# Selective scan of a graph network: the product with the rows of B on GpSimd instead of VectorE

## The chip, the cores and the metric

The kernel runs on one core of a Trainium2 chip. The metric is the device time of one execution in microseconds (us); smaller is better. The engines are named as in the profile: PE (TensorE, matmuls), DVE (VectorE), ACT (ScalarE), POOL (GpSimd), SP (SyncE, which issues most of the transfers).

## The reference, cut to what matters

The whole program is a graph neural network of several branches over 3125 nodes with 256 features. The change is in one of them, a selective scan (Mamba) over the nodes in an order by degree. With 256 channels and 16 states the reference computes

```
dA  = exp(dt[:, :, None] * A)                      # node, channel, state
dBx = (dt * xc)[:, :, None] * Bm[:, None, :]
def step(h, t):
    dA_t, dBx_t, C_t = t
    h = dA_t * h + dBx_t
    return (h, h @ C_t)
_, y = lax.scan(step, zeros((256, 16)), (dA, dBx, Cm))
```

For each channel and each state s this is a linear recurrence over the 3125 nodes (padded to NP = 3200): h[n] = dA[n] * h[n-1] + u[n] * B[s, n], with u = dt * xc; and y[n] is the sum over the 16 states of h[n] * C[s, n].

## The kernel before, in words

The branch is the function `mamba`. Its channels lie on the 128 partitions, in two halves (`ct` = 0 and 1), and the 3200 nodes lie along a row of each partition. The phases ahead of the loop leave two tiles in SBUF, `dt` and `u` (both 128 x 2 x 3200, f32), and in device memory `dbc`, whose rows are dt's factors, the 16 rows of B and the 16 rows of C.

The loop that the change touches is in the phases `mamb0` and `mamb1`, one for each half, one behind the other, each with a barrier of all engines around it. In each half there are S = 16 states, and for each state s:

- SP loads a row of B and a row of C, each spread over all 128 partitions (a 128 x 3200 tile, 1600 KB), into a ring of three tiles `bc` (L2078). The rows come in the order B0, C0, B1, C1 and so on; row q goes into tile q % 3. Before it loads row q, SP waits until the product that used row q - 3 is done: the semaphore `s_x` for a row of B, `s_hc` for a row of C. SP's queue is in order, so a row that waits holds back those behind it.
- ACT makes `dA` = exp(dt * A[s]) (L2086). There is one `dA` tile, so the exponential of state s waits for the scan of s - 1 (`s_h`).
- DVE makes st[s % 2] = u * B (L2098), after a wait on the row's load and on PE having read what was in that tile two states before (`s_y`). Then it scans: hs = recurrence over dA and st (L2101). Then it multiplies with C: st[s % 2] = hs * C (L2104). All three are instructions over 128 x 3200 elements in f32.
- PE adds st[s % 2] into `acc` in PSUM by 14 matmuls with the identity, which is the sum over states (L2113), and counts `s_y`.

At the end of a half ACT copies `acc` into `yT` (L2089). GpSimd has no work in these two phases. Elsewhere in the program GpSimd fills constants, issues plain and indirect transfers (gathers and scatters of node rows, L1791, L1927, L2523).

Another stage is needed to read the prediction. In the attention's preparation DVE runs L1392, which subtracts a tile of flags from a tile of scores (128 x 3200, both in SBUF) and takes the maximum of the row, while GpSimd issues at L1791 the 25 indirect transfers that sort the rows of x; these read the row numbers from the SBUF tile `g_rank`. L1927 is a gather by the same tile in the stage behind the scan.

The semaphore waits of the three DVE instructions of a state stand in this order:

```
dve.wait_ge(s_bc[B % RING3], ...)      # the row of B has landed
dve.wait_ge(s_y, s - 1)                # PE has read st[s % 2]
... product with B ... inc s_x
dve.wait_ge(s_x, s + 1); dve.wait_ge(s_dA, s + 1)
... scan ... inc s_h
dve.wait_ge(s_h, s + 1); dve.wait_ge(s_bc[C % RING3], ...)
... product with C ... inc s_hc
```

Of the kernel before, what the change touches and what calls it, by code (L numbers as in the profile page):

```python
# [5 lines left out]
ALU, ACT, AX = mybir.AluOpType, mybir.ActivationFunctionType, mybir.AxisListType  # L6
P = 128
# [3 lines left out]
NP = T * P  # L11
E = 100000
C = -(-E // P)
# [960 lines left out]
def nodes(a):  # L974

    return a.rearrange("(t p) f -> p t f", p=P)


def row(a):

    return a.partition_broadcast(P)
# [973 lines left out]
def mamba(nc, g, raw_dram, z_dram, conv_w, conv_b, x_w, dt_w, dt_b, A_log, D_par, out_w, ym_dram):  # L1955

    S, R, K = 16, 16, 4
    dbc_dram = nc.dram_tensor("dbc", (R + 2 * S, NP), F32).ap()
    xc_dram = nc.dram_tensor("conv_x", (2, P, NP), F32).ap()
    with Phase(nc, "mam") as top:  # L1960
# [13 lines left out]
        u = top.sb("u", [P, 2, NP])  # L1974
        with Phase(nc, "mama") as ph:
            xsT = ph.sb("xsT", [P, 2, NP])
            raw = ph.sb("raw", [P, 2, K - 1 + NP])
            with Phase(nc, "mamac") as pp:
                s_in, s_v, s_c = pp.sems("in", "v", "c")
                block = pp.block()  # L1980

                @block.vector
                def _(dve):
                    v = Tick(s_v, dve)
                    v(nc.vector.memset(raw[:, :, 0:K - 1], 0.0))
                    for k in range(2):
                        dve.wait_ge(s_in, 16 * (k + 1))
                        v(nc.vector.tensor_scalar(xsT[:, k, :], raw[:, k, 0:NP], cw[:, k, 0:1], None, ALU.mult))
                        for c in range(1, K):
                            ins = nc.vector.scalar_tensor_tensor(xsT[:, k, :], raw[:, k, c:c + NP], cw[:, k, c:c + 1],  # L1990
                                                                 xsT[:, k, :], ALU.mult, ALU.add)
                            v(ins)
                        dve.sem_inc(s_c, 1)
# [13 lines left out]
            with Phase(nc, "mamad") as pp:  # L2007
                dbc = pp.sb("dbc", [R + 2 * S, NP])
                s_st = pp.sem("st")
                with Phase(nc, "mamae") as pq:  # L2010
                    s_st = pq.sem("st")
                    block = pq.block()
# [8 lines left out]
                with Phase(nc, "mamag") as pq:  # L2021
                    s_st = pq.sem("st")
                    block = pq.block()
# [8 lines left out]
            with Phase(nc, "mamas") as pp:  # L2032

                s_v, s_a, s_b = pp.sems("v", "a", "b")
                block = pp.block()
# [18 lines left out]
        with Phase(nc, "mamb") as mid:  # L2054
            yT = mid.sb("yT", [P, 2, NP])
            for ct in range(2):
                with Phase(nc, f"mamb{ct}") as ph:
                    ident = g.ident
                    RING3 = 3
                    bc = [ph.sb(f"bc{u}", [P, NP]) for u in range(RING3)]  # L2060
                    dA = ph.sb("dA", [P, NP])
                    st = [ph.sb(f"st{k}", [P, NP]) for k in range(2)]
                    hs = ph.sb("hs", [P, NP])
                    acc = ph.ps("acc", [P, NP])
                    s_dA, s_x, s_h, s_hc, s_y = ph.sems("dA", "x", "h", "hc", "y")
                    s_bc = ph.sems(*(f"bc{u}" for u in range(RING3)))
                    block = ph.block()

                    @block.sync
                    def _(sp):  # L2070
                        for q in range(2 * S):
                            before = q - RING3
                            if before >= 0 and before % 2 == 0:
                                sp.wait_ge(s_x, before // 2 + 1)
                            if before >= 0 and before % 2 == 1:
                                sp.wait_ge(s_hc, before // 2 + 1)
                            at = R + (q % 2) * S + q // 2
                            sp.dma_start(bc[q % RING3][:, :],  # L2078
                                         row(dbc_dram[at:at + 1, :].rearrange("o n -> (o n)"))).then_inc(s_bc[q % RING3], 16)

                    @block.scalar
                    def _(act):
                        for s in range(S):
                            if s:
                                act.wait_ge(s_h, s)
                            nc.scalar.activation(dA[:, :], dt[:, ct, :], ACT.Exp, scale=A[:, ct, s:s + 1]).then_inc(s_dA, 1)  # L2086
                        act.wait_ge(s_y, S)
                        for a, b in BANKS:
                            nc.scalar.copy(yT[:, ct, a:b], acc[:, a:b])  # L2089

                    @block.vector
                    def _(dve):
                        for s in range(S):
                            B, C, k = 2 * s, 2 * s + 1, s % 2
                            dve.wait_ge(s_bc[B % RING3], 16 * (B // RING3 + 1))
                            if s > 1:
                                dve.wait_ge(s_y, s - 1)
                            nc.vector.tensor_tensor(st[k][:, :], u[:, ct, :], bc[B % RING3][:, :], ALU.mult).then_inc(s_x, 1)  # L2098
                            dve.wait_ge(s_x, s + 1)
                            dve.wait_ge(s_dA, s + 1)  # L2100
                            nc.vector.tensor_tensor_scan(hs[:, :], dA[:, :], st[k][:, :], 0.0, ALU.mult, ALU.add).then_inc(s_h, 1)  # L2101
                            dve.wait_ge(s_h, s + 1)
                            dve.wait_ge(s_bc[C % RING3], 16 * (C // RING3 + 1))
                            nc.vector.tensor_tensor(st[k][:, :], hs[:, :], bc[C % RING3][:, :], ALU.mult).then_inc(s_hc, 1)  # L2104

                    @block.tensor
                    def _(pe):
                        for a, b in BANKS:
                            nc.tensor.matmul(acc[:, a:b], g.zeros[:, 0:P], g.zeros[:, 0:b - a], start=True, stop=False)
                        for s in range(S):  # L2110
                            pe.wait_ge(s_hc, s + 1)
                            for a, b in BANKS:
                                last = nc.tensor.matmul(acc[:, a:b], ident[:, :], st[s % 2][:, a:b], start=False, stop=s == S - 1)  # L2113
                            last.then_inc(s_y, 1)
            with Phase(nc, "mamo") as ph:

                xc = ph.sb("xc", [P, 2, NP])
                z = u
                out = dt
                outv = out[:, :, :].rearrange("p k n -> p (k n)").rearrange("p (t d) -> p t d", d=D)  # L2120
                mm = [ph.ps(f"mm{k}", [P, BANK]) for k in range(2)]
                s_in, s_v, s_r, s_m, s_e, s_st = ph.sems("in", "v", "r", "m", "e", "st")
                pairs = [range(a, min(a + 2, T)) for a in range(0, T, 2)]
                block = ph.block()

                @block.sync
                def _(sp):
                    sp.dma_start(xc[:, :, :], xc_dram.rearrange("k p n -> p k n")).then_inc(s_in, 16)
                    sp.dma_start(z[:, :, :], z_dram.rearrange("k p n -> p k n")).then_inc(s_in, 16)
                    sp.wait_ge(s_e, len(pairs))  # L2130
                    sp.dma_start(nodes(ym_dram), outv).then_inc(s_st, 16)
                    sp.wait_ge(s_st, 16)

                @block.vector
                def _(dve):
                    v = Tick(s_v, dve)
                    dve.wait_ge(s_in, 32)
                    for k in range(2):
                        v(nc.vector.scalar_tensor_tensor(yT[:, k, :], xc[:, k, :], cols[:, 2, k:k + 1], yT[:, k, :], ALU.mult, ALU.add))
                        v(nc.vector.tensor_tensor(yT[:, k, :], yT[:, k, :], z[:, k, :], ALU.mult))  # L2140
                    dve.sem_inc(s_r, 1)

                @block.tensor
                def _(pe):
                    pe.wait_ge(s_r, 1)
                    for q, pr in enumerate(pairs):
                        if q > 1:
                            pe.wait_ge(s_e, q - 1)
                        for n, t in enumerate(pr):
                            for k in range(2):  # L2150
                                last = nc.tensor.matmul(mm[q % 2][:, n * D:(n + 1) * D], yT[:, k, t * P:(t + 1) * P], outT[:, k, :],
                                                        start=k == 0, stop=k == 1)
                        last.then_inc(s_m, 1)

                @block.scalar
                def _(act):
                    for q, pr in enumerate(pairs):
                        act.wait_ge(s_m, q + 1)
                        nc.scalar.copy(outv[:, pr[0]:pr[-1] + 1, :].rearrange("p t d -> p (t d)"), mm[q % 2][:, 0:len(pr) * D]).then_inc(s_e, 1)
# [1051 lines left out]
```

## Time and profile before

| what | value |
|---|---|
| time, median of 3 runs | 7294.37 us (7288.66 to 7294.43) |
| the profiled execution | 7285.24 us |
| its span, first to last instruction | 7283.2 us |
| DVE busy | 4073.0 us, 56% of the span |
| PE busy | 4336.7 us, 60% |
| ACT busy | 1805.0 us, 25% |
| POOL busy | 2119.8 us, 29% |
| mean granted clock of PE, share of full speed | 0.795 |

A busy share is a mean over a program of many stages with different limits. The loop of the change is about 470 us of the span, from 2545 to 3020 us after its start, or the slices 15 to 17 of the 40 into which the page divides the span (a slice is 182 us).

### The profile page before, as it was taken

What the parts mean: (1) busy time and instruction counts of PE and PEld (TensorE: products, weight loads), DVE (VectorE), ACT (ScalarE), POOL (GpSimd) and SP (SyncE); (2) the same over time, 40 slices, a digit from 0 to 9 for tenths busy, and PEclk for the clock granted to TensorE, in tenths of its full rate; (3) what the DMA queues carried; (4) which work ended last, traced back from release to release, by engine and by line L of the source; (5) the groups of instructions that cost most, each with busy time, mean ns of one, the idle gap of its engine ahead of it and who ended that gap; (6) DMA issues with size and microseconds to landing.
All of it is one profiled execution on the core that took longest, in us unless ns stands there. A gap on an engine that the chain in (4) does not pass through costs nothing. (4 is left out here: it accounts for less than half of the span.)

```text
span 7283.2 us, 88155 instructions
## 1 busy us (share of the span) xinstructions
PE 4336.7 (60%) x19066; PEld 2341.2 (32%) x19067; DVE 4073.0 (56%) x6157; ACT 1805.0 (25%) x2723; POOL 2119.8 (29%) x2216
## 2 busy tenths in 40 slices
PE   4888376233997155435785677666776555520683
PEld 2454375111443022234442334333443222210221
DVE  8986276598997598623442334323342122229994
ACT  1475011013884322123430111101111000010452
POOL 0000000400000000010027777577776777710000
PEclk9999587666998577778897899878997666765896
DMA  1471675434664265422556677666676555543443
GB/s 38 153 235 40 217 251 179 137 116 130 180 180 135 79 248 216 162 87 70 186 204 182 202 228 230 203 189 206 223 236 178 159 160 161 162 138 104 149 135 106
DMA packets 502480, 1200.79 MB, mean 165 GB/s; under 512 B 65596, under 2 KB 295153, under 8 KB 481614
## 3 DMA queue, kind: packets, MB, share of 16 engines
q1 hardware_dynamic: 331018, 596.59, 25.0%
q0 software_dynamic: 141200, 464.73, 21.4%
q10 hardware_dynamic: 30180, 138.53, 5.2%
q8 instruction: 34, 0.56, 0.0%
q14 instruction: 48, 0.39, 0.0%
HBM read 924.95 MB, written 274.66 MB: 165 GB/s over the span
## 5 line engine op out<-in xcount | busy, mean ns | idle before, releaser
L2523 POOL DMA_INDIRECT rel1s_rows<-rel_table,rel1s_at x672 | 646.4, 962 | 242.7 <-issue 195.9
L2523 POOL DMA_INDIRECT rel0s_rows<-rel_table,rel0s_at x672 | 647.1, 963 | 217.9 <-issue 197.8
L2523 POOL DMA_INDIRECT rel2s_rows<-rel_table,rel2s_at x672 | 638.2, 950 | 240.6 <-issue 202.3
L2655 PE MATMUL rel2s_acc<-rel2s_rows,rel2s_hot 128*128 x764 | 398.1, 537 | 426.5 <-SPq L2511 418.4
L1653 PE MATMUL gatx_acc<-gatx_w,gatx_feat 128*65 128x400 f32 x1600 | 541.0, 501 | 24.9 <-DVE gatx_w L1545 24.9
L1927 POOL DMA_INDIRECT mixa_y<-y_sorted,g_rank x25 | 23.7, 949 | 1541.8 <-PEq L78 1534.5
L2655 PE MATMUL rel0s_acc<-rel0s_rows,rel0s_hot 128*128 x764 | 312.6, 432 | 264.9 <-SPq L2511 261.2
L2655 PE MATMUL rel1s_acc<-rel1s_rows,rel1s_hot 128*128 x764 | 311.8, 432 | 259.4 <-SPq L2511 257.4
L2113 PE MATMUL mamb_acc<-mamb_st,g_ident 128*128 128x512 f32 (+1 forms) x448 | 258.7, 745 | 206.9 <-DVE mamb_st L2104 206.9
L1545 DVE SCALAR_TENSOR_TENSOR gatx_w<-gatx_w,gatx_adj 128x1600 f32<-128x1600 f32 x200 | 363.6, 1819 | 0.5 <-ACT gatx_w L1601 0.5
L1392 DVE CUSTOM_DVE_ANT_0 gatm_junk<-gatm_srow,gatm_gone 128x3200 bf16<-128x3200 f32 x100 | 343.5, 3489 | 33.8 <-DMA gatm_srow<-gat_scores 29.5
L1653 PE MATMUL latx_acc<-latx_w,latx_feat 128*65 128x400 f32 x800 | 290.8, 507 | 101.7 <-DVE latx_w L1545 101.7
L1653 PEld LDWEIGHTS gatx_acc<-gatx_w,gatx_feat 128*65 128x65 f32 x1600 | 221.1, 138 | 341.5 <-issue 315.1
L438 PE MATMUL adj_acc<-adj_high,adj_low 128*128 x1196 | 274.0, 354 | 63.4 <-DVE adj_high L395 55.6
L2655 PEld LDWEIGHTS rel2s_acc<-rel2s_rows,rel2s_hot 128*128 x764 | 99.5, 130 | 625.6 <-issue 610.6
L395 DVE TENSOR_TENSOR adj_high<-adj_num,adj_mine 128x1600 f16 x299 | 294.9, 986 | 0.0
L2658 PE MATMUL rel2s_acc<-rel2s_rows,rel2s_hot 128*128 x764 | 278.9, 365 | 0.0
L2540 DVE COPY rel2s_at<-g_rows x168 | 29.4, 175 | 378.2 <-SPq L2511 374.9
L876 PE MATMUL agg_acc<-agg_split,agg_strip 128*128 128x192 bf16 (+1 forms) x2500 | 234.4, 251 | 0.1
L2658 PE MATMUL rel0s_acc<-rel0s_rows,rel0s_hot 128*128 x764 | 231.8, 303 | 0.0
L2658 PE MATMUL rel1s_acc<-rel1s_rows,rel1s_hot 128*128 x764 | 230.7, 302 | 0.0
L2113 PEld LDWEIGHTS mamb_acc<-mamb_st,g_ident 128*128 128x128 f32 x448 | 112.3, 259 | 354.1 <-DVE mamb_st L2104 213.8
(609 smaller groups left out, 9383.9 us busy)
## 6 DMA issues: line engine op xcount, KB each, us to landing
mamb_bc<-dbc SPq DMA_DIRECT2D x64, 1600.0 KB, 6.6
agg_strip<-strips SPq DMA_DIRECT2D x100, 800.0 KB, 5.9
gatx_adj<-adj SPq DMA_DIRECT2D x200, 400.0 KB, 3.0
adj<-adj_counts SPq DMA_DIRECT2D x25, 1600.0 KB, 7.1
latx_adj<-adj SPq DMA_DIRECT2D x100, 400.0 KB, 3.1
rel_table<-rel0p_prod POOLq DMA_DIRECT2D x25, 1536.0 KB, 6.3
rel_table<-rel0s_prod ACTq DMA_DIRECT2D x25, 1536.0 KB, 6.5
rel_table<-rel1s_prod ACTq DMA_DIRECT2D x25, 1536.0 KB, 6.4
```

The source lines that it names most:

```text
L395: nc.vector.tensor_tensor(slot_of(high, slot).rearrange("p a k n q -> p (a k) n q"), num1[:, :, :].unsqueeze(1).to_broadcast([P, Q // 2, W ...
L438: last = nc.tensor.matmul(bank[:, 0:W16], low[:, bass.ds(slot, 1), :, i].rearrange("p a n -> p (a n)"), high[:, bass.ds(slot, 1), i // 2, ...
L876: last = nc.tensor.matmul(acc[u][:, 0:W], strip[u][:, s * P:(s + 1) * P], split[:, s, :], start=False, stop=False)
L1392: last = nc.vector.tensor_tensor_reduce(out=junk[:, h, :], in0=srow[:, h, :], in1=gone[u][:, :], scale=1.0, scalar=-3e38, op0=ALU.subtract ...
L1545: nc.vector.scalar_tensor_tensor(w[u][:, :, :], w[u][:, :, :], 1.0, adj[u][:, :].unsqueeze(1).to_broadcast([P, 2, J]), ALU.min, ALU.mult). ...
L1653: last = nc.tensor.matmul(acc[k][h][:, a, 0:J // 2], feat[u][:, h * 65:(h + 1) * 65], w[u][:, h, a * (J // 2):(a + 1) * (J // 2)], start=F ...
L1927: pool.indirect_dma_start(buf[:, t, :], None, table, at).then_inc(s_m, 16)
L2113: last = nc.tensor.matmul(acc[:, a:b], ident[:, :], st[s % 2][:, a:b], start=False, stop=s == S - 1)
L2523: pool.indirect_dma_start(rows[:, u, k, :], None, table, bass.IndirectOffsetOnAxis(ap=at[:, n:n + 1], axis=0)).then_inc(s_in[u], 16)
L2540: nc.vector.tensor_copy(at[:, bass.ds(dve.snap(slot * B), B)], g.rows[:, bass.ds(chunk, B)]).then_inc(s_at, 1)
L2655: one = nc.tensor.matmul(acc[a][:, :], to, row[:, 0:2 * D], start=fresh and k == 0, stop=False)
L2658: last = nc.tensor.matmul(acc[a][:, D:2 * D], to, row[:, 2 * D:3 * D], start=False, stop=False)
```

## The change: what it does

The product u * B goes from DVE to GpSimd. The tile `hs` is gone; `st` becomes a ring of three tiles, so that GpSimd may be up to two states ahead. DVE scans in place (st = recurrence over dA and st) and multiplies with C in place. GpSimd waits for the row of B and, from the fourth state on, for PE having read the tile three states before. The order of SP's loads and its waits are unchanged in the text; `s_x` is now counted by GpSimd. PE reads st[s % 3].

```diff
-                    st = [ph.sb(f"st{k}", [P, NP]) for k in range(2)]
-                    hs = ph.sb("hs", [P, NP])
+                    st = [ph.sb(f"st{k}", [P, NP]) for k in range(RING3)]
...
                     @block.vector
                     def _(dve):
                         for s in range(S):
-                            B, C, k = 2 * s, 2 * s + 1, s % 2
-                            dve.wait_ge(s_bc[B % RING3], 16 * (B // RING3 + 1))
-                            if s > 1:
-                                dve.wait_ge(s_y, s - 1)
-                            nc.vector.tensor_tensor(st[k][:, :], u[:, ct, :], bc[B % RING3][:, :], ALU.mult).then_inc(s_x, 1)
+                            C, k = 2 * s + 1, s % RING3
                             dve.wait_ge(s_x, s + 1)
                             dve.wait_ge(s_dA, s + 1)
-                            nc.vector.tensor_tensor_scan(hs[:, :], dA[:, :], st[k][:, :], 0.0, ALU.mult, ALU.add).then_inc(s_h, 1)
+                            nc.vector.tensor_tensor_scan(st[k][:, :], dA[:, :], st[k][:, :], 0.0, ALU.mult, ALU.add).then_inc(s_h, 1)
                             dve.wait_ge(s_h, s + 1)
                             dve.wait_ge(s_bc[C % RING3], 16 * (C // RING3 + 1))
-                            nc.vector.tensor_tensor(st[k][:, :], hs[:, :], bc[C % RING3][:, :], ALU.mult).then_inc(s_hc, 1)
+                            nc.vector.tensor_tensor(st[k][:, :], st[k][:, :], bc[C % RING3][:, :], ALU.mult).then_inc(s_hc, 1)
+
+                    @block.gpsimd
+                    def _(pool):
+                        for s in range(S):
+                            B, k = 2 * s, s % RING3
+                            pool.wait_ge(s_bc[B % RING3], 16 * (B // RING3 + 1))
+                            if s >= RING3:
+                                pool.wait_ge(s_y, s - RING3 + 1)
+                            nc.gpsimd.tensor_tensor(st[k][:, :], u[:, ct, :], bc[B % RING3][:, :], ALU.mult).then_inc(s_x, 1)
...
-                                last = nc.tensor.matmul(acc[:, a:b], ident[:, :], st[s % 2][:, a:b], start=False, stop=s == S - 1)
+                                last = nc.tensor.matmul(acc[:, a:b], ident[:, :], st[s % RING3][:, a:b], start=False, stop=s == S - 1)
```

## Rows read from the trace of the kernel before

**Rows 1.** The page: busy time of engines, and busy tenths in 40 slices.
```profile
PE 4336.7 (60%) x19066; PEld 2341.2 (32%) x19067; DVE 4073.0 (56%) x6157; ACT 1805.0 (25%) x2723; POOL 2119.8 (29%) x2216
...
DVE  8986276598997598623442334323342122229994
...
POOL 0000000400000000010027777577776777710000
```

**Rows 2.** Groups by line, 2550 to 3030 us: busy us, mean ns | idle before, releaser.
```profile
L2113 PE MATMUL mamb_acc<-mamb_st,g_ident 128*128 128x512 f32 x384 | 251.6, 824 | 206.9 <-DVE mamb_st L2104 206.9
L2101 DVE TENSOR_TENSOR_SCAN mamb_hs<-mamb_dA,mamb_st 128x3200 f32<-128x3200 f32 x32 | 218.4, 6825 | 1.1
...
L2104 DVE TENSOR_TENSOR mamb_st<-mamb_hs,mamb_bc 128x3200 f32<-128x3200 f32 x32 | 111.7, 3491 | 1.1
L2098 DVE TENSOR_TENSOR mamb_st<-mam_u,mamb_bc 128x3200 f32<-128x3200 f32 x32 | 111.5, 3485 | 26.1 <-DMA mamb_bc<-dbc 26.1
L2086 ACT ACTIVATE mamb_dA<-mam_dt,mam_A 128x3200 f32<-128x3200 f32 x31 | 91.8, 2962 | 332.3 <-DVE mamb_hs L2101 332.1 <-PEq L78 0.3
L2113 PE MATMUL mamb_acc<-mamb_st,g_ident 128*128 128x128 f32 x64 | 12.3, 274 | 0.0
```

**Rows 3.** Timeline of one state of the loop: start us, duration us, engine, line.
```profile
2580.15 3.48 DVE L2098 TENSOR_TENSOR mamb_st<-mam_u,mamb_bc 128x3200 f32<-128x3200 f32 x1
...
2583.67 6.83 DVE L2101 TENSOR_TENSOR_SCAN mamb_hs<-mamb_dA,mamb_st 128x3200 f32<-128x3200 f32 x1
...
2590.53 3.49 DVE L2104 TENSOR_TENSOR mamb_st<-mamb_hs,mamb_bc 128x3200 f32<-128x3200 f32 x1
2590.53 2.96 ACT L2086 ACTIVATE mamb_dA<-mam_dt,mam_A 128x3200 f32<-128x3200 f32 x1 [10.83 <-DVE mamb_hs L2101]
2593.93 3.48 DVE L2098 TENSOR_TENSOR mamb_st<-mam_u,mamb_bc 128x3200 f32<-128x3200 f32 x1
```

**Rows 4.** POOL's own plain instructions, groups by line over the whole span.
```profile
L122 POOL IOTA const_num<- 128x3200 int32 x1 | 2.8, 2785 | 0.0
...
L121 POOL CAST g_ident<-g_ident 128x128 bf16<-128x128 f32 x1 | 0.3, 284 | 0.1
...
L113 POOL MEMSET g_ident<- 128x128 f32 x1 | 0.2, 204 | 0.3 <-POOLq L3194 0.3
```

**Rows 5.** Timeline of POOL in the stage of L1392: two of nine issues.
```profile
1389.57 3.08 POOL L1791 DMA_INDIRECT sorted_x<-gati_side_buf,g_rank  x1 [0.30 <-issue]
1392.96 3.10 POOL L1791 DMA_INDIRECT sorted_x<-gati_side_buf,g_rank  x1 [0.31 <-issue]
```

**Rows 6.** Timeline of DVE in the same microseconds.
```profile
1388.33 3.49 DVE L1392 CUSTOM_DVE_ANT_0 gatm_junk<-gatm_srow,gatm_gone 128x3200 bf16<-128x3200 f32 x1
...
1391.74 3.49 DVE L1392 CUSTOM_DVE_ANT_0 gatm_junk<-gatm_srow,gatm_gone 128x3200 bf16<-128x3200 f32 x1
...
1395.15 3.49 DVE L1392 CUSTOM_DVE_ANT_0 gatm_junk<-gatm_srow,gatm_gone 128x3200 bf16<-128x3200 f32 x1
```

**Rows 7.** Instructions of lines L1791 and L1927: duration ns min/median/max, first and last start.
```profile
L1791 POOL DMA_INDIRECT sorted_x<-gati_side_buf,g_rank x25: 2387/3108/3908, 1383.2 to 1467.5; - x25
...
L1927 POOL DMA_INDIRECT mixa_y<-y_sorted,g_rank x25: 942/946/1006, 3094.2 to 3124.3; - x25
```

**Rows 8.** Timeline of a handover from POOL to DVE, 73 to 76 us.
```profile
73.32 2.13 POOL L416 IOTA adj_numi<- 128x800 int32 x1 [62.16 <-POOLq L78]
...
75.48 0.58 DVE L374 CAST adj_num<-adj_numi 128x800 f16<-128x800 int32 x1 [2.04 <-POOL adj_numi L416]
```

**Rows 9.** The tile of the loaded rows: time from issue to landing of its transfers.
```profile
DMA to landing us min/median/max: 6.0/6.6/14.1
```

**Rows 10.** Waits of SP's queue, 2550 to 3030 us: us in total, times, longest us.
```profile
SPq L2078 <- DVE mamb_st L2104: 281.3, 28, 10.1
SPq L2078 <- DVE mamb_st L2098: 104.2, 30, 9.2
```

## The prediction

> **What bounds the kernel now.** I read the page first, then the change's own stage, then, because the change puts two engines side by side that never meet in that stage, a stage where they do meet. In the page [rows 1] DVE is busy 56% of the span, which says little by itself; the slices say more. POOL stands at 0 in the slices that hold lines L2098 to L2113 (15 to 17 of 40), and DVE at 9, 8 and 6 (the last also holds the next stage's start). So GpSimd is free there and VectorE full: the edit has a bottleneck to work on.
>
> The groups of that stage [rows 2] give the loop's content: 32 scans of 6.825 us, 32 products with C of 3.491 us and 32 products with B of 3.485 us, with idle time in front only of the two first products (26.1 us in total, a DMA). ACT works 2.962 us per state and waits 332 us for the scan; PE needs 251.6 + 12.3 us for 32 states, 8.2 us each. Neither is near the loop's period. That period is seen in the timeline of two states [rows 3]: the product with B starts at 2580.15 and the next one at 2593.93, so 13.78 us, with the three DVE instructions back to back: 2580.15, 2583.67, 2590.53, 2593.93. In those distances a scan takes 6.86 us and a product with C 3.40, together 10.26; the product with B takes the remaining 3.52. VectorE alone sets the time of this stage, 32 x 13.78 = 441 us of the span.
>
> **The change, part by part.** Removed from DVE: 32 products with B, 3.52 us each, so at the very best 32 x 3.52 = 113 us.
>
> Added to POOL: 32 products of the same form, 128 x 3200 in f32 with two inputs. The trace has no two-input arithmetic on POOL, so I bound its price P. From below: an IOTA of 128 x 3200, which reads nothing, takes 2.785 us [rows 4]. What an input costs is seen between a MEMSET of 128 x 128 (0.204 us) and a CAST of 128 x 128 (0.284 us) [rows 4]: 80 ns for 128 elements, 0.625 ns each. Two inputs of 3200 elements on top of the IOTA are 2.785 + 2 x 2.0 = 6.79 us, my value for P. From above: if the second input cost a whole further one-input pass (2.785 + 2.0 = 4.79 us), P would be 9.57 us. The value is nearest to the rows for plain walks in a row of elements, as the product's is. The Trainium skill's GPSIMD Engine Reference, section 3.1, has an f32 tensor_tensor add of 2048 elements at 4.497 us; scaled to 3200 that is an estimate of 7.03 us, by which the time below would be 8 us longer; no run here shows it.
>
> Now what lies beside what. If POOL's product ran freely beside DVE, P would be hidden. The trace shows what happens to POOL beside a DVE instruction with two SBUF inputs. At L1392 DVE subtracts one SBUF tile from another and takes the maximum, 3200 elements in 3.49 us, back to back, while POOL issues the scatters of L1791 [rows 5, 6]. The POOL instruction that starts at 1389.57 lasts 3.08 us and ends at 1392.65, 0.91 us after DVE went to its next instruction at 1391.74; the next starts at 1392.96 and ends at 1396.06, 0.91 after DVE's 1395.15. The nine issues that begin in the 28 us around them all end 0.9 us after a DVE instruction. A gather of as many rows by the same index tile, in a stage where DVE is idle, takes 0.946 us in the median, against 3.108 here [rows 7]; one is a scatter and the other a gather, but ends tied to DVE's speak for waiting. So POOL stood still until the DVE instruction ended and did its 0.9 us of work then. DVE itself lost nothing (3.49 us at 3200 elements, as in rows 2), because that work is short.
>
> The scan (dA and st) and the product with C (st and bc) are also DVE instructions with two SBUF inputs, and POOL's product reads two SBUF tiles for its whole length. I therefore take POOL's product and the two DVE instructions as excluding each other. The Trainium skill's page SBUF — State Buffer, section Who interferes with whom, says the same as a rule: a DVE instruction with two SBUF inputs contends with a GpSimd instruction that reads SBUF, and the second to start blocks until the first is through. It speaks against the change: by it the product is not hidden, without it most of it is (first rival); the trace agrees, with the 0.91 us after each DVE end.
>
> Sum of a state then: 10.26 (scan and C on DVE) + 6.79 (POOL) + two handovers. One from POOL to DVE is seen at 75.48, 0.03 us after the IOTA's end at 73.32 + 2.13 [rows 8]; I take 0.03 for the other way too. 10.26 + 6.79 + 0.06 = 17.11 us against 13.78: 3.33 us more per state, 32 x 3.33 = 107 us. Who gets in first does not matter: whether POOL slips in between scan and C or after C, each state pays all three in turn, and no state has a moment in which neither side can work: the row of B for state s can be loaded once the product with C of s-2 is done and lands 6.6 us later [rows 9], while DVE alone needs 10.26 for the state between.
>
> What else the edit moves. SP: the wait that frees a row of B now looks at POOL's product; behind it in SP's queue stands the next row. SP already waits 281.3 us for the product with C and 104.2 for that with B [rows 10], and a row has over 17 us to land; cost nothing; without that slack it would be 6.6 us once. That ring is also why "two states ahead" is only the length of the tile ring: B(s) arrives after C(s-2). PE: st(s-3) must be summed before POOL overwrites it; 8.2 us of PE against a period of 17.1; nothing. ACT: exp starts at the scan's end (2590.53) and takes 2.96; its cover shrinks from 6.92 us (C and B) to C's 3.40 plus POOL's turn; still enough by 0.44 us alone. In place: the scan and the product with C keep their shapes and inputs; nothing. First use of the product on POOL: the CAST, IOTA and MEMSET of rows 4 show no long first instance; nothing, bounded by one P. Start of each half: the first product waits for the same DMA, and its P is in the 32.
>
> Total: the profiled execution took 7285.2 us (span 7283.2); 7285.2 + 107 = 7392. The median of the runs shown is 9.1 us above that execution, so I expect 7401 as a median.
>
> **Rivals.** (a) No exclusion: POOL runs beside DVE. For it: what POOL was held up by at L1391-1392 is issuing DMAs, not arithmetic. Then the loop is set by B: C(s-2) done, 0.03 to SP, 6.6 to landing, 6.79 on POOL, 0.03, scan 6.86, C 3.40 = 23.71 us for two states, 11.86 each, 1.92 less than now. Over 15 steps of each half, less a first product that is 3.3 us longer: 2 x (28.8 - 3.3) = 51 us; 7243. With a shorter load or P it goes down to DVE's 10.26, 113 us, 7181. This is the other side: faster. It decides as soon as POOL and DVE overlap by over 3.33 us a state. Against it: rows 5 to 7.
>
> (b) The engines share the input path element by element. The scan needs it half of its time (6.83 us where the product takes 3.49 for as many elements), 3.4; C 3.49; POOL 6.79: 13.7 us a state, as now: 7291, no change. Against it: a shared path would have let POOL finish inside DVE's 3.49 us at L1392.
>
> (c) Exclusion with another P. It is a loss only above 13.78 - 10.32 = 3.46 us. At an IOTA's 2.79, the lowest bound, the time is 7294 - 21 = 7273; at one input's 4.79 it is 7337; at 9.57 it is 7490. These are the ends of the forecast's own range; most of its weight lies between 7370 and 7450.
>
> **How the numbers follow.** Exclusion 0.78, (a) 0.11, (b) 0.11. A measurement here can tell about 0.2%, 15 us. Exclusion is slower nearly always (0.76) with 0.01 each for same and faster; (a) is faster; (b) splits into 0.07 same, 0.02 faster, 0.02 slower. Slower 0.78, same 0.08, faster 0.14. The range runs from 7270 (the IOTA bound and (b)) to 7490 and leaves out (a) and the edges of (b), under 2 in 10; the likeliest case's own range is 7337 to 7490.
>
> **What would show it.** Right: a POOL group of 32 products; the distance from scan to scan near 17.1 us; scan and C keep 6.8 and 3.5 us, or one of the three instructions is shown longer by the time that it stood still, never all three at their own lengths side by side; this stage 107 us longer. Wrong: products on POOL beside scans, both at full speed, or a period of 10 to 12 us; a period near 13.7 would speak for (b). P is mis-sized if the period differs from 17.1 by just what POOL's product does from 6.79.

## The result, and the profile after

The changed kernel takes 7394.66 us in the median of 6 runs (7388.4 to 7397.49), the kernel before 7294.4 us (7288.66 to 7298.0): a ratio of 1.0136, 95% interval 1.0123 to 1.0149. It is slower by 100 us. The forecast was 7401 us, in a range from 7270 to 7490.

The groups by line of the changed stage (2545 to 3150 us; busy us, mean ns of one | idle before, releaser) answer to [rows 2]:

```profile
L2099 DVE TENSOR_TENSOR mamb_st<-mamb_st,mamb_bc 128x3200 f32<-128x3200 f32 x32 | 256.3, 8010 | 1.1
L2108 POOL TENSOR_TENSOR mamb_st<-mam_u,mamb_bc 128x3200 f32<-128x3200 f32 x32 | 247.4, 7737 | 1292.9 <-DMA mamb_bc<-dbc 1292.9
L2096 DVE TENSOR_TENSOR_SCAN mamb_st<-mamb_dA,mamb_st 128x3200 f32<-128x3200 f32 x32 | 244.9, 7652 | 67.0 <-POOL mamb_st L2108 67.0
```

The 111.5 us of the product with B have left DVE, and still DVE is busy for 256.3 + 244.9 = 501 us instead of 441.6, with two instructions per state instead of three. The mean of the product with C has gone from 3491 to 8010 ns at the same shape. An instruction that gets longer without more elements goes more slowly, or stands still for part of its time, and a mean does not tell which: the view of the tile gives the spread (ns min/median/max, first and last start):

```profile
L2108 POOL TENSOR_TENSOR mamb_st<-mam_u,mamb_bc x32: 6912/7112/12731, 2555.5 to 3094.1; 128x3200 f32<-128x3200 f32 x32
L2096 DVE TENSOR_TENSOR_SCAN mamb_st<-mamb_dA,mamb_st x32: 6808/6812/13529, 2562.4 to 3104.7; 128x3200 f32<-128x3200 f32 x32
L2099 DVE TENSOR_TENSOR mamb_st<-mamb_st,mamb_bc x32: 3491/10050/10189, 2569.3 to 3111.5; 128x3200 f32<-128x3200 f32 x32
```

GpSimd's product takes 6.91 us where nothing holds it, the scan 6.81, the product with C 3.49. The excess over these, 256.3 - 32 x 3.49 = 144.6 us and 244.9 - 32 x 6.81 = 27 us, is 22 times 6.56 us on the product with C and 4 times 6.7 us on the scan; the 6 remaining states are the 6 times (67.0 us in all) that DVE idles until GpSimd's product is done, the starts of the two halves among them. 22 + 4 + 6 = 32: each state pays for GpSimd's product once, at one place or another. GpSimd's own instruction takes 7.11 us in the median, hardly more than its 6.91, so the two engines do not share: VectorE stands still. The timeline of the usual state (start us, duration us), beside [rows 3]:

```profile
2698.13 6.81 DVE L2096 TENSOR_TENSOR_SCAN mamb_st<-mamb_dA,mamb_st 128x3200 f32<-128x3200 f32 x1
...
2704.64 7.05 POOL L2108 TENSOR_TENSOR mamb_st<-mam_u,mamb_bc 128x3200 f32<-128x3200 f32 x1 [9.78 <-DMA mamb_bc<-dbc]
2704.98 10.06 DVE L2099 TENSOR_TENSOR mamb_st<-mamb_st,mamb_bc 128x3200 f32<-128x3200 f32 x1
...
2714.97 6.81 DVE L2096 TENSOR_TENSOR_SCAN mamb_st<-mamb_dA,mamb_st 128x3200 f32<-128x3200 f32 x1
```

GpSimd gets its row of B while the scan is still running, and comes in at the scan's end. The product with C is shown from 2704.98, yet it ends 10.06 us later, 3.35 us after GpSimd's end at 2711.69: 3.49 is what it takes by itself, so it waits in its first 6.6 us and works in its last 3.49. Scan to scan is 16.84 us, where it was 13.78. The other order is seen too. GpSimd's row came 0.7 us after a product with C had begun (2603.06), so GpSimd worked behind it while DVE idled for 6.83 us, and its next product, right behind, held the scan, at 13.53 us, in place of the product with C:

```profile
2603.78 16.45 POOL L2108 TENSOR_TENSOR mamb_st<-mam_u,mamb_bc 128x3200 f32<-128x3200 f32 x2 [10.84 <-DMA mamb_bc<-dbc]
...
2613.38 13.53 DVE L2096 TENSOR_TENSOR_SCAN mamb_st<-mamb_dA,mamb_st 128x3200 f32<-128x3200 f32 x1 [6.83 <-POOL mamb_st L2108]
2626.95 3.49 DVE L2099 TENSOR_TENSOR mamb_st<-mamb_st,mamb_bc 128x3200 f32<-128x3200 f32 x1
```

The stage, from SP's first load of a row (2545.74 before, 2548.59 after) to its first load of the next stage (3023.73 before, 3124.17 after), has gone from 478.0 to 575.6 us, 97.6 us longer; the medians differ by 100. The views of these loads' tiles, before and then after (the two last times are the first and the last start):

```profile
L2078 SPq DMA_DIRECT2D mamb_bc<-dbc x64: 319/320/426, 2545.7 to 2988.2; - x64
L2128 SPq DMA_DIRECT2D mamo_xc<-conv_x x1: 371/371/371, 3023.7 to 3023.7; - x1
```
```profile
L2077 SPq DMA_DIRECT2D mamb_bc<-dbc x64: 319/320/433, 2548.6 to 3088.3; - x64
L2132 SPq DMA_DIRECT2D mamo_xc<-conv_x x1: 370/370/370, 3124.2 to 3124.2; - x1
```

The spans of these two executions differ by 110 us; the 12.7 us beyond the stage's 97.6 lie ahead of it (2.85) and behind it (9.86), where the edit changes nothing. So the stage's length, and not the span of one execution, is compared below for all kernels.

### The profile page after: what moved, and what is told of

Its sections match the earlier page's. It is cut to its first block and busy times, and to the rows that moved or that the text cites. A ratio compares the mean times of both kernels' runs of the same rounds, so it can differ in the third digit from the quotient of the medians.

```text
span 7393.5 us, 88153 instructions
## 1 busy us (share of the span) xinstructions
PE 4330.7 (59%) x19066; PEld 2334.3 (32%) x19067; DVE 4132.0 (56%) x6125; ACT 1806.4 (24%) x2723; POOL 2373.7 (32%) x2248
## 5 line engine op out<-in xcount | busy, mean ns | idle before, releaser
L2108 POOL TENSOR_TENSOR mamb_st<-mam_u,mamb_bc 128x3200 f32<-128x3200 f32 x32 | 247.4, 7737 | 1292.9 <-DMA mamb_bc<-dbc 1292.9
L2659 PE MATMUL rel1s_acc<-rel1s_rows,rel1s_hot 128*128 x764 | 316.2, 436 | 258.7 <-SPq L2515 255.9
L2659 PE MATMUL rel0s_acc<-rel0s_rows,rel0s_hot 128*128 x764 | 310.9, 431 | 262.9 <-SPq L2515 259.4
L2117 PE MATMUL mamb_acc<-mamb_st,g_ident 128*128 128x512 f32 (+1 forms) x448 | 243.1, 706 | 320.1 <-DVE mamb_st L2099 320.1
L1392 DVE CUSTOM_DVE_ANT_0 gatm_junk<-gatm_srow,gatm_gone 128x3200 bf16<-128x3200 f32 x100 | 343.5, 3489 | 33.9 <-DMA gatm_srow<-gat_scores 29.6
L2096 DVE TENSOR_TENSOR_SCAN mamb_st<-mamb_dA,mamb_st 128x3200 f32<-128x3200 f32 x32 | 244.9, 7652 | 67.0 <-POOL mamb_st L2108 67.0
L2099 DVE TENSOR_TENSOR mamb_st<-mamb_st,mamb_bc 128x3200 f32<-128x3200 f32 x32 | 256.3, 8010 | 1.1
```

The lines of the kernel that those rows point to most:

```text
L1392: last = nc.vector.tensor_tensor_reduce(out=junk[:, h, :], in0=srow[:, h, :], in1=gone[u][:, :], scale=1.0, scalar=-3e38, op0=ALU.subtract ...
L2096: nc.vector.tensor_tensor_scan(st[k][:, :], dA[:, :], st[k][:, :], 0.0, ALU.mult, ALU.add).then_inc(s_h, 1)
L2099: nc.vector.tensor_tensor(st[k][:, :], st[k][:, :], bc[C % RING3][:, :], ALU.mult).then_inc(s_hc, 1)
L2108: nc.gpsimd.tensor_tensor(st[k][:, :], u[:, ct, :], bc[B % RING3][:, :], ALU.mult).then_inc(s_x, 1)
L2117: last = nc.tensor.matmul(acc[:, a:b], ident[:, :], st[s % RING3][:, a:b], start=False, stop=s == S - 1)
L2659: one = nc.tensor.matmul(acc[a][:, :], to, row[:, 0:2 * D], start=fresh and k == 0, stop=False)
```

## The experiments

The theory: GpSimd's product, which reads SBUF, and a VectorE instruction with two SBUF inputs do not run at the same time. Its rivals: any two instructions of these engines exclude each other; the late row of B sets the loop; working in place costs the time; the engines share a path element by element, which has no run of its own and is judged by the length of a state. The edits of e1 to e6 are against the changed kernel. e1, e2 and e6 leave out a factor or a product, as their expectations say; they are there for their times alone.

**e1: GpSimd only writes.**

```diff
-nc.gpsimd.tensor_tensor(st[k][:, :], u[:, ct, :], bc[B % RING3][:, :], ALU.mult).then_inc(s_x, 1)
+nc.gpsimd.memset(st[k][:, :], 1.0).then_inc(s_x, 1)
```

> GpSimd's product is left out and a memset of the same 128 x 3200 tile stands in its place, with the same waits: GpSimd writes as much and reads nothing. Theory (GpSimd's reads of SBUF exclude the scan and the product with C): scan and product with C keep 6.8 and 3.5 us, the memset stands beside them, 10.3 to 10.6 us a state, 6.5 x 32 = 208 us under the changed kernel, about 7187 us. Rival (any GpSimd instruction and any VectorE instruction exclude each other, writes too): 10.26 + 2.7 = 13.0 us a state, about 7272 us. Rival (the wait for the row of B sets the loop, not the exclusion): (7.1 + 2.7 + 10.3) / 2 = 10.1, as the theory, so this run does not tell those two apart.

Measured: one run, 7181.36 us; stage 369.5 us. The timelines of DVE and of POOL around one memset:

```profile
2701.17 6.82 DVE L2096 TENSOR_TENSOR_SCAN mamb_st<-mamb_dA,mamb_st 128x3200 f32<-128x3200 f32 x1
2708.02 3.49 DVE L2099 TENSOR_TENSOR mamb_st<-mamb_st,mamb_bc 128x3200 f32<-128x3200 f32 x1
2711.43 6.82 DVE L2096 TENSOR_TENSOR_SCAN mamb_st<-mamb_dA,mamb_st 128x3200 f32<-128x3200 f32 x1
```
```profile
2707.56 2.77 POOL L2108 MEMSET mamb_st<- 128x3200 f32 x1 [7.59 <-DMA mamb_bc<-dbc]
```

The memset lies from 2707.56 to 2710.33, across the end of a scan and most of a product with C, and neither is longer. A state takes 10.26 us. Writing alone holds up nothing; the rival of any two instructions falls.

**e2: GpSimd reads one input.**

```diff
-nc.gpsimd.tensor_tensor(st[k][:, :], u[:, ct, :], bc[B % RING3][:, :], ALU.mult).then_inc(s_x, 1)
+nc.gpsimd.tensor_copy(st[k][:, :], u[:, ct, :]).then_inc(s_x, 1)
```

> GpSimd copies u in place of multiplying it with B, so one SBUF input instead of two, with the same waits; the factor B is left out. Theory (one read of SBUF is enough to exclude): 10.26 + 4.8 less the 0.2 us by which the two overlap, 14.8 us a state, 2.0 x 32 = 64 us under the changed kernel, about 7330 us; the copy itself near 4.8 us where it is not held up. Rival (only a GpSimd instruction with two inputs excludes): (7.1 + 4.8 + 10.3) / 2 = 11.1 us a state, about 7211 us.

Measured: one run, 7260.08 us; stage 443.7 us. That is neither number. The view of the tile (ns min/median/max) shows why:

```profile
L2108 POOL COPY mamb_st<-mam_u x32: 2848/3137/5933, 2555.5 to 2964.7; 128x3200 f32<-128x3200 f32 x32
...
L2099 DVE TENSOR_TENSOR mamb_st<-mamb_st,mamb_bc x32: 3491/5954/5984, 2565.2 to 2977.9; 128x3200 f32<-128x3200 f32 x32
```

The product with C is held up in 26 of the 32 states, by 5.95 - 3.49 = 2.46 us, so a GpSimd instruction that reads one SBUF tile is enough to exclude, as the theory has it. But the copy costs 2.85 us where it is not held up, not 4.8: the exclusion was right and the price wrong. That price was taken from the rows from which the prediction built P; more of it below.

**e3: half of the columns on each engine.**

```diff
-nc.gpsimd.tensor_tensor(st[k][:, :], u[:, ct, :], bc[B % RING3][:, :], ALU.mult).then_inc(s_x, 1)
+nc.gpsimd.tensor_tensor(st[k][:, 0:HALF], u[:, ct, 0:HALF], bc[B % RING3][:, 0:HALF], ALU.mult).then_inc(s_x, 1)
...
+nc.vector.tensor_tensor(st[k][:, HALF:NP], u[:, ct, HALF:NP], bc[B % RING3][:, HALF:NP], ALU.mult).then_inc(s_x2, 1)
```

> GpSimd multiplies the first 1600 columns with B and VectorE the other 1600, all else as changed. Theory (each engine pays its turn): 10.26 + 1.8 on VectorE + 3.4 on GpSimd = 15.4 us a state, 1.4 x 32 = 45 us under the changed kernel, about 7350 us, halfway to the kernel before. Rival (half a product fits beside VectorE's work, the exclusion is not for the whole instruction): 12.1 us a state, about 7240 us.

Measured: one run, 7344.29 us; stage 526.3 us. Scan to scan is 15.31 us (2695.74 to 2711.05). The product with C is at 6.68 us in the median, 3.19 more than its own time, for half a product on GpSimd; with the whole product it was 6.56 more. The view of the tile:

```profile
L2105 DVE TENSOR_TENSOR mamb_st<-mamb_st,mamb_bc x32: 3491/6680/6689, 2564.8 to 3057.7; 128x3200 f32<-128x3200 f32 x32
```

The wait follows the length of GpSimd's instruction, as the theory has it; the rival's 12.1 us a state falls.

**e4: the product back on VectorE, ring and in-place work kept.** The edit puts the removed product of VectorE in front of the scan again, with `st[k]` from the ring of three, and removes the GpSimd block.

> The product with B goes back to VectorE; the ring of three tiles and the recurrence and the product with C in place stay. Theory (the whole loss is GpSimd's product): 13.78 us a state, the time of the kernel before within 10 us, about 7294 us. Rival (working in place, or the ring, costs or gives something): any difference over 15 us from the kernel before.

Measured: 7293.33 us, ratio to the kernel before 1.0001 (0.9992 to 1.0010); stage 477.9 us. The ring and working in place cost and give nothing; the whole loss is the move to GpSimd.

**e5: a ring of four rows.**

```diff
-bc = [ph.sb(f"bc{u}", [P, NP]) for u in range(RING3)]
+ROWS = 4
+bc = [ph.sb(f"bc{u}", [P, NP]) for u in range(ROWS)]
...
-before = q - RING3
+before = q - ROWS
```

> The ring of rows has four tiles instead of three, so that the row of B of state s is released by GpSimd's own product of s-2 and its load is some 7 us earlier; all else as changed. Theory (exclusion; the sum of the three instructions sets the loop): 16.8 us a state still, 7395 us within 10. Rival (the late row of B keeps GpSimd from being two states ahead, and that sets the loop): DVE's idle time and the states fall towards 10.3 to 13 us, 7180 to 7270 us.

Measured: 7392.02 us, ratio to the kernel before 1.0138 (1.0123 to 1.0154); stage 577.6 us. The rows do come earlier: GpSimd is now at times two products ahead. The timelines of POOL and of DVE:

```profile
2713.36 22.95 POOL L2109 TENSOR_TENSOR mamb_st<-mam_u,mamb_bc 128x3200 f32<-128x3200 f32 x2 [14.27 <-DMA mamb_bc<-dbc]
```
```profile
2712.62 6.82 DVE L2097 TENSOR_TENSOR_SCAN mamb_st<-mamb_dA,mamb_st 128x3200 f32<-128x3200 f32 x1
2719.47 10.04 DVE L2100 TENSOR_TENSOR mamb_st<-mamb_st,mamb_bc 128x3200 f32<-128x3200 f32 x1
2729.44 13.55 DVE L2097 TENSOR_TENSOR_SCAN mamb_st<-mamb_dA,mamb_st 128x3200 f32<-128x3200 f32 x1
```

Two of GpSimd's products stand one behind the other (x2), the first at the cost of the product with C (10.04), the second at the cost of the scan (13.55). Over the stage 20 states pay in the product with C, 10 in the scan and 2, the starts of the halves, in idle time. Being ahead only moves the payment. The rival of the late row falls.

**e6: a VectorE instruction with one input in place of the product with C.**

```diff
-nc.vector.tensor_tensor(st[k][:, :], st[k][:, :], bc[C % RING3][:, :], ALU.mult).then_inc(s_hc, 1)
+nc.vector.tensor_reduce(top[:, :], st[k][:, :], AX.X, ALU.max).then_inc(s_hc, 1)
```

> VectorE's product with C is replaced by a maximum along the row of the scanned tile, one SBUF input over 3200 elements; the product with C is left out and TensorE sums the scanned tile. Theory (only VectorE instructions with two SBUF inputs are excluded): the maximum keeps about 3.4 us and runs beside GpSimd's product, only the scan waits; GpSimd's product starts as the row of B lands, 7 us after the instruction that releases it, so a state takes 7.1 + 6.6 = 13.4 to 13.8 us, about 7290 us. Rival (GpSimd's product excludes any VectorE instruction): 16.8 us a state, about 7393 us, with the maximum shown at 10 us as the product with C is now.

Measured: one run, 7306.13 us; stage 479.2 us, 13.6 us a state, within the theory's 13.4 to 13.8; the time is 16 us above its 7290. The timelines of DVE and of POOL:

```profile
2698.95 6.83 DVE L2097 TENSOR_TENSOR_SCAN mamb_st<-mamb_dA,mamb_st 128x3200 f32<-128x3200 f32 x1 [3.27 <-POOL mamb_st L2109]
2705.80 3.49 DVE L2100 TENSOR_REDUCE mamb_top<-mamb_st 128x1 f32<-128x3200 f32 x1
2712.55 6.82 DVE L2097 TENSOR_TENSOR_SCAN mamb_st<-mamb_dA,mamb_st 128x3200 f32<-128x3200 f32 x1 [3.26 <-POOL mamb_st L2109]
```
```profile
2702.20 10.32 POOL L2109 TENSOR_TENSOR mamb_st<-mam_u,mamb_bc 128x3200 f32<-128x3200 f32 x1 [3.29 <-DMA mamb_bc<-dbc]
```

GpSimd's product has its row at 2702.20, stands still until the scan's end at 2705.78 and then works for 6.74 us, to 2712.52. The maximum lies right in that stretch and takes its own 3.49 us. This instruction with one SBUF input is not held up; the scan, with two, does not run beside GpSimd's product. The maximum is another operation than the product that it replaces, so the next pair of runs changes only the place of an input.

**e7 and e8: the scan's first input in PSUM.** If the exclusion hangs on SBUF inputs, then a scan whose dA lies in PSUM should run beside GpSimd's product. So that `acc` and `dA` can both lie in PSUM, the loop goes by halves of the nodes: 32 turns of 1600 nodes in each half of the channels; VectorE keeps the last column of each state in `carry` and starts the second half's scan from it; rows of B and of C have a ring of four half tiles each, and `st` has four. e8 is the same kernel with `dA` in SBUF. The edit of e7, cut, against the kernel before:

```diff
-dA = ph.sb("dA", [P, NP])
-acc = ph.ps("acc", [P, NP])
+dA = ph.ps("dA", [P, 4 * BANK])
+acc = ph.ps("acc", [P, 4 * BANK])
...
+start = carry[:, s:s + 1] if h else 0.0
+nc.vector.tensor_tensor_scan(st[k][:, :], dA[:, 0:HALF], st[k][:, :], start, ALU.mult, ALU.add).then_inc(s_h, 1)
...
+nc.vector.tensor_copy(carry[:, s:s + 1], st[k][:, HALF - 1:HALF]).then_inc(s_k, 1)
```

> The loop goes by halves of the nodes (1600 at a time, 64 turns in all, each half's last value carried over by a small copy), so that exp(dt*A) fits in PSUM: the scan then has one SBUF input and one in PSUM; rows in two rings of four half tiles; the product with C as before with two SBUF inputs. Theory (exclusion is by SBUF reads): GpSimd's half product, 3.5 us, runs beside the scan of 3.4 us, and only the product with C, 1.8 us, is excluded: 5.3 to 5.7 us a turn, 64 turns 340 to 365 us, 7195 to 7240 us, faster than both kernels; the loads would need 290 GB/s. Rival (the scan is excluded wherever its inputs lie): 8.6 us a turn, about 7405 us.

> The same kernel by halves of the nodes with exp(dt*A) in SBUF, so that the scan has two SBUF inputs again; nothing else differs from the kernel with it in PSUM. Theory (exclusion is by SBUF reads): 3.4 + 1.8 + 3.4 = 8.5 to 8.7 us a turn, about 7400 us. Rival (the gain, if there is one, comes from the halves and the longer rings): the same time as with exp(dt*A) in PSUM.

Measured: with dA in PSUM 7267.87 us, ratio to the kernel before 0.9965 (0.9953 to 0.9978), stage 452.1 us; with dA in SBUF 7386.65 us, 1.0122 (1.0106 to 1.0137), stage 570.1 us. One tile's place is worth 119 us, but the first of the two numbers misses its range, 7195 to 7240. The view of the tile in e7 and then in e8 (ns min/median/max):

```profile
L2111 DVE TENSOR_TENSOR mamb_st<-mamb_st,mamb_bcc x64: 1824/2025/5121, 2558.4 to 2990.2; 128x1600 f32<-128x1600 f32 x64
L2105 DVE TENSOR_TENSOR_SCAN mamb_st<-mamb_dA,mamb_carry,mamb_st x32: 3535/3543/3549, 2665.3 to 2986.7; 128x1600 f32<-128x1600 f32 x32
```
```profile
L2105 DVE TENSOR_TENSOR_SCAN mamb_st<-mamb_dA,mamb_carry,mamb_st x32: 3536/3544/6854, 2697.4 to 3107.0; 128x1600 f32<-128x1600 f32 x32
```

In e7 the scans are never held up (3549 ns at most; in e8 26 of the 64 take 6.84 us or more). The products with C are, 23 of the 64 by 3.0 to 3.3 us, up to 5121 ns. GpSimd starts when a tile is free or its last product has ended, wherever DVE stands, often as a product with C begins. The expectation had silently put GpSimd's product beside the scan; nothing in the kernel did.

**e9: GpSimd told when to start.** The edit is against e7: the product with B of turn j waits until VectorE has done the product with C of turn j - 2, and so falls beside the scan of turn j - 1.

```diff
 pool.wait_ge(s_bcb[j % RING4], 16 * (j // RING4 + 1))
+if j > 1:
+    pool.wait_ge(s_hc, j - 1)
```

> The kernel by halves of the nodes with exp(dt*A) in PSUM, and one wait more: GpSimd starts the product of turn j only when VectorE has done the product with C of turn j-2, so that it stands beside a scan and not beside a product with C. Theory (a scan with one input in PSUM is not excluded, a product with two SBUF inputs is): the products with C keep 1.8 us nearly all, a turn takes 5.35 to 5.6 us instead of 6.6, some 70 us less than without the wait, 7190 to 7215 us. Rival (the turns of 6.6 us were set by the loads or by TensorE, and the exclusion had little part in it): no gain, 7260 us or more.

Measured: 7185.26 us (7181.9 to 7193.37), ratio to the kernel before 0.9853 (0.9839 to 0.9866); stage 375.6 us. That is 5 us below the foot of the expected range and 108 us under the kernel before: it beats both. A turn in the timeline of all engines:

```profile
2699.34 3.56 POOL L2122 TENSOR_TENSOR mamb_st<-mam_u,mamb_bcb 128x1600 f32<-128x1600 f32 x1 [1.81 <-DVE mamb_st L2111]
2699.39 3.55 DVE L2105 TENSOR_TENSOR_SCAN mamb_st<-mamb_dA,mamb_carry,mamb_st 128x1600 f32<-128x1600 f32 x1 [0.19 <-issue]
...
2702.97 1.82 DVE L2111 TENSOR_TENSOR mamb_st<-mamb_st,mamb_bcc 128x1600 f32<-128x1600 f32 x1
2704.72 3.54 DVE L2105 TENSOR_TENSOR_SCAN mamb_st<-mamb_dA,mamb_carry,mamb_st 128x1600 f32<-128x1600 f32 x1
```

GpSimd's product and the scan lie side by side from 2699.4 to 2702.9, each at its own length, and the product with C follows when GpSimd has just ended. A turn is 5.33 us here. The view of the tile has the products with C at their own length in the median, and GpSimd's at its own throughout:

```profile
L2122 POOL TENSOR_TENSOR mamb_st<-mam_u,mamb_bcb x64: 3549/3556/3566, 2548.6 to 2902.5; 128x1600 f32<-128x1600 f32 x64
L2111 DVE TENSOR_TENSOR mamb_st<-mamb_st,mamb_bcc x64: 1824/1826/2542, 2555.9 to 2911.3; 128x1600 f32<-128x1600 f32 x64
```

A wait that was added has made the kernel faster by 83 us in the medians against e7 (77 us in the stage), because it puts GpSimd's product beside the scan, which it does not hold up. The rival, that loads or TensorE set e7's turns, falls.

**e10: the control, the product on VectorE in the same kernel.** The edit of e7, with the product with B on VectorE ahead of the scan and no GpSimd block.

> The kernel by halves of the nodes with exp(dt*A) in PSUM, the product with B back on VectorE and GpSimd idle. Theory (what the kernel with GpSimd gains is its product beside the scan): 3.5 + 1.8 + 1.8 = 7.1 us a turn, 455 us for 64 turns, within 25 us of the kernel before, 7290 to 7320 us. Rival (the halves, the PSUM tile or the longer rings bring the gain): under 7250 us.

Measured: 7298.4 us, ratio to the kernel before 1.0007 (0.9998 to 1.0016); stage 486.7 us. The halves, the longer rings and PSUM gain nothing by themselves (the stage is 9 us longer than before); e9's gain is GpSimd's product beside the scan.

All stages side by side:

```
kernel                                    stage us
before                                    478.0
changed                                   575.6
e1 GpSimd writes only                     369.5
e2 GpSimd reads one input                 443.7
e3 half of the columns each               526.3
e4 product back on VectorE                477.9
e5 four rows in the ring                  577.6
e6 maximum for the product with C         479.2
e7 halves of nodes, dA in PSUM            452.1
e8 halves of nodes, dA in SBUF            570.1
e9 as e7, GpSimd's start timed            375.6
e10 as e7, product on VectorE             486.7
```

## Why the prediction was right, and where it was not

- **Bottleneck.** VectorE sets the stage: right. With 3.52 us of a state taken off it and nothing put in the way (e1), a state takes 10.26 us, the sum that the prediction read from [rows 3].
- **Exclusion, from a stage of the trace in which the engines meet.** Right, and now shown from both sides: on GpSimd's side it takes a read (e1 against e2), on VectorE's side two SBUF inputs (e6, and e7 against e8). What [rows 5, 6] showed in instructions that only issue transfers carried over to arithmetic. The Trainium skill's page SBUF — State Buffer, section Who interferes with whom, has the rule in this form; the runs agree, with 10.05 us against 3.49 for a product with two SBUF inputs and 3.49 for a maximum with one. In one point the measurement differs from the rule, by which the second to start waits for the whole of the first instruction: the hold is 6.56 us of GpSimd's 6.91.
- **Who gets in first does not matter.** Right: 22 states pay in the product with C, 4 in the scan, 6 in idle time, and e5, which changes the order, stays within 3 us. It is not quite exact: where DVE idled in between, two states took 34.14 us (2596.22 to 2630.36), against 33.68 for two usual ones.
- **The price P.** The number came out, 6.79 against a measured 6.91 us, but by luck: its working failed. It made each input cost 2.0 us for 3200 elements on top of an instruction that reads nothing. e1 and e2 have the three cases in the same shape: memset 2.76, copy 2.85, product 6.91 us. The first input costs 0.08 us, the second 4.06. The two errors nearly cancelled in the sum, and where only one of them counted, in e2, the same rows were wrong by 2 us a state. The 0.08 us between memset and copy at 3200 elements are as much as the 0.080 between MEMSET and CAST at 128 [rows 4]: what the prediction took for a price per element looks like a cost per instruction, though a CAST to bf16 is not quite a copy. The Trainium skill's GPSIMD Engine Reference, section 3.1, gave an estimate of 7.03 us by its figure for 2048 elements, as far above 6.91 as 6.79 lies below. The Trainium skill's GPSIMD Engine Reference, section 4.1, has one-input work on GpSimd at roughly line rate and two-input work about two times slower than on VectorE; the runs agree on the second, with 6.91 us against 3.49, and the copy's 2.85 us does not speak against the first.
- **The sum.** 3.33 us a state were forecast, 107 us; the stage grew by 97.6. The term that was too large is GpSimd's turn with its handovers, 6.85 us: DVE is held for only 6.56 of the 6.91 us, as some 0.35 us of GpSimd's instruction overlap with VectorE's work (e2: 2.46 of 2.85; e3: 3.19, of the 3.55 that half a product takes in e9). So the turn came out shorter than forecast although P is longer. 32 x (6.85 - 6.56) = 9 us, the difference of 107 and 97.6.
- **Rivals.** (a), no exclusion, and with it the row of B as the bound: a state takes 16.84 us and not 11.86, and e5, with earlier rows, leaves the time where it was. (b), sharing by elements, would have left about 13.7 us a state and no instruction standing still; the state is 16.84 and the product with C is held for 6.56 of GpSimd's 6.91 us. (c) never came into play: P is far above the 3.46 us from which the change loses.
- **Costs set to nothing.** In place and ring: nothing, by e4. PE, ACT: after the change no wait of GpSimd is for PE, and none of DVE in the loop is for ACT or for a row; its only one is for GpSimd (67.0 us, 6 times). SP: nothing, but not by the 17 us that the prediction gave a row. In the usual state SP issues the row of B at 2698.24, when a product with C has ended, and it lands at 2704.64, only 0.30 us before the scan's end. Where it came later, GpSimd missed that place and took the next, at nearly the same price. The first product on GpSimd took 6.92 us, no longer than the others.

What stays open: why 0.35 us of GpSimd's instruction overlap, and by what the two engines exclude each other inside the chip. The runs show only with which operands they do, and for how long.

## What to carry to other kernels

In these runs, work that reads SBUF and was moved from VectorE to GpSimd was hidden beside VectorE instructions with one SBUF input (a maximum, a scan with its other input in PSUM); beside products and scans over two SBUF tiles nearly all of it was added to the time (6.56 of 6.91 us), so there the move pays only if GpSimd's turn is shorter than what VectorE sheds, 3.52 us here. Where a free engine fails to help, look for a stage of the trace in which the two engines already meet, and read the ends of one against the ends of the other. And an exclusion can be designed around: put one input in PSUM and tell the second engine when to start, as in e9, 1.5% under the kernel before where the change was 1.4% over it.

## What the runs showed of the hardware that was not expected

- GpSimd reads one f32 tile at nearly no cost over writing it (128 x 3200: memset 2.76 us, copy 2.85 us), and a second one for 4.06 us more (6.91 us).
- A scan over 1600 elements with one input in PSUM takes 3.48 us and is not held up by GpSimd's reads; with both inputs in SBUF it takes 3.48 us alone and up to 6.85 beside them.
- A held instruction is shown as started: the time that it stands still is inside its duration, and no wait of the profile names GpSimd for it. The product with C has 1.1 us of idle time in front of it in all, and 144.6 us within.
